# Two subtractions, two score banks and the output rows reordered in a two-layer graph network

### What does this kernel compute?

```python
def _gat_heads(x, adj, W, a):                     # dense graph attention
    Wh = jnp.einsum('bnf,hfo->bhno', x, W)
    e = f1[:, :, :, None] + f2[:, :, None, :]     # f1, f2: Wh times the halves of a
    e = jnp.where(e > 0, e, LEAKY_ALPHA * e)
    e = jnp.where(adj[None, None] > 0, e, NEG_INF)
    return jnp.einsum('bhnm,bhmo->bhno', softmax(e), Wh)

def _L0_gnn_ref(x, ...):                          # 4 heads of 256, then one of 256
    h = elu(_gat_heads(x, adj, W_heads, a_heads))
    out = elu(_gat_heads(concat_heads(h), adj, W_out[None], a_out[None])[:, 0])
    y = jnp.maximum(out @ w1 + b1, 0.0) @ w2 + b2 + out
    return (y - mean(y)) / jnp.sqrt(var(y) + LN_EPS) * ln_gamma + ln_beta

def _L1_gnn_ref(h, ...):                          # 8 heads of 32, masked by adj
    attn = softmax(jnp.where(mask, -jnp.inf, q @ k^T * scale))
    return (attn @ v) @ Wo.T + bo

x = layernorm(x + _L0_gnn_ref(x, ...))            # x: 64 graphs, 128 nodes, 256 features, float32
x = layernorm(x + _L1_gnn_ref(x, ...))
```

### Which lines change?

Four things are done. VectorE forms the feed-forward block's low part directly behind the sum y2, ahead of the row statistics of y2. The two score products of stage A exchange their PSUM banks. The low part of graph 1's heads is subtracted on VectorE, at the start of the next iteration, instead of on GpSimd. ScalarE writes the output rows behind the copy of v instead of near the end of the iteration; on GpSimd the small operations that lead to them now precede the `x1b` sum. The diff, with moved blocks shown once:

```diff
-    ("add_scores_0", "b5", "A", "leaky_0"), ("add_scores_1", "b6", "A", "leaky_1"),
+    ("add_scores_0", "b6", "A", "leaky_0"), ("add_scores_1", "b5", "A", "leaky_1"),
...
+        gat_low = [pool_done["gat_low_0"], dve_done["gat_low_1"]]
...
-                    pe.wait_ge(pool_done[f"gat_low_{b}"], n_b)
+                    pe.wait_ge(gat_low[b], n_b)
...
                         .then_inc(act_done["v_ready"], 1)
+                if E:
+                    par = g["E"].base % 2
+                    act.wait_ge(pool_done["shift2_ready"], n_e)
+                    if g["E"].base >= 2:
+                        act.wait_ge(stored[par], g["E"].half().times(16).value())
+                    for b in range(G):
+                        a = act.activation(out_s[:, par, b], y2[:, par, b], ACT.Identity, bias=shift2[:, b:b + 1],
+                                           scale=rstd2[:, b:b + 1])
+                    a.then_inc(act_done["out_ready"], 1)
                 if D:
                     act.wait_ge(pe_done["x1_t_done"], n_d)
...
                 if A:
-                    for b in range(G):
-                        pool.wait_ge(gat_high[b], n_a)
-                        pool.tensor_tensor(gat_gp[1][:, b].rearrange("p k n -> p (k n)"), gat_g[:, b, :],
-                                           gat_gp[0][:, b].rearrange("p k n -> p (k n)").bitcast(F32), ALU.subtract)\
-                            .then_inc(pool_done[f"gat_low_{b}"], 1)
+                    pool.wait_ge(act_done["gat_high_0"], n_a)
+                    pool.tensor_tensor(flat(gat_gp[1][:, 0], "k n"), gat_g[:, 0, :], flat(gat_gp[0][:, 0], "k n").bitcast(F32),
+                                       ALU.subtract).then_inc(pool_done["gat_low_0"], 1)
...
                     dve.tensor_tensor(y2[:, par], at("proj")[:].rearrange("p (b n) -> p b n", b=G), x1b[:, par],
                                       ALU.add).then_inc(dve_done["y2_ready"], 1)
-                    dve.wait_ge(dve_done["y2_ready"], n_e)
-                    row_stats(y2[:, par], stats2, dve_done["y2_stats"])
                 if D:
                     dve.wait_ge(act_done["hid_high"], n_d)
                     dve.tensor_tensor(flat(hid_p[1][:], "k b n"), flat(hid[:], "k b n"),
                                       flat(hid_p[0][:], "k b n").bitcast(F32), ALU.subtract).then_inc(dve_done["hid_low"], 1)
+                if B:
+                    dve.wait_ge(dve_done["gat_high_1"], n_b)
+                    dve.tensor_tensor(flat(gat_gp[1][:, 1], "k n"), gat_g[:, 1, :], flat(gat_gp[0][:, 1], "k n").bitcast(F32),
+                                      ALU.subtract).then_inc(dve_done["gat_low_1"], 1)
+                if E:
+                    dve.wait_ge(dve_done["y2_ready"], n_e)
+                    row_stats(y2[:, g["E"].base % 2], stats2, dve_done["y2_stats"])
```

More of the change, by code:

```diff
@@ L272, in build @@
                         "gat2_ready gat2_low qk_rec_ready_0 qk_rec_ready_1 qk_norm_0 qk_norm_1 "
-                        "gat_ready_0 gat_ready_1 gat_high_1 mha_t_low y2_ready y2_stats y2_mv")
+                        "gat_ready_0 gat_ready_1 gat_high_1 gat_low_1 mha_t_low y2_ready y2_stats y2_mv")
         pool_done = sems("xb_ready vare_ready rstd_ready vare1_ready rstd1_ready vare2_ready rstd2_ready "
-                         "shift2_ready minus_mean2 x1b_ready h_ready gat_low_0 gat_low_1")
+                         "shift2_ready minus_mean2 x1b_ready h_ready gat_low_0")
         gat_high = [act_done["gat_high_0"], dve_done["gat_high_1"]]
+        gat_low = [pool_done["gat_low_0"], dve_done["gat_low_1"]]
         x_landed = [ctx.enter_context(nc.semaphore(f"x_landed_{i}")) for i in range(2)]
@@ L820, in body @@
                                    bias=-1.0).then_inc(act_done["gat2_exp"], 1)
[L821 to L825, removed]
-                    for b in range(G):
-                        a = act.activation(out_s[:, par, b], y2[:, par, b], ACT.Identity, bias=shift2[:, b:b + 1],
-                                           scale=rstd2[:, b:b + 1])
-                    a.then_inc(act_done["out_ready"], 1)
                 if B:
@@ L882, in body @@
                                       pool_done["rstd1_ready"], n_d)
[L883 to L888, removed]
                 if E:
@@ L898, in body @@
                     pool.tensor_tensor(shift2[:], minus_mean2[:], rstd2[:], ALU.mult).then_inc(pool_done["shift2_ready"], 1)
-                if A:
-                    for b in range(G):
-                        pool.wait_ge(gat_high[b], n_a)
-                        pool.tensor_tensor(gat_gp[1][:, b].rearrange("p k n -> p (k n)"), gat_g[:, b, :],
-                                           gat_gp[0][:, b].rearrange("p k n -> p (k n)").bitcast(F32), ALU.subtract)\
-                            .then_inc(pool_done[f"gat_low_{b}"], 1)
+                if D:
+                    par = g["D"].base % 2
+                    pool.wait_ge(dve_done["x1_ready"], n_d)
+                    for b in range(G):
+                        p = pool.tensor_tensor(x1b[:, par, b], x1[:, b], bo_r[:], ALU.add)
+                    p.then_inc(pool_done["x1b_ready"], 1)
+                if A:
+                    pool.wait_ge(act_done["gat_high_0"], n_a)
+                    pool.tensor_tensor(flat(gat_gp[1][:, 0], "k n"), gat_g[:, 0, :], flat(gat_gp[0][:, 0], "k n").bitcast(F32),
+                                       ALU.subtract).then_inc(pool_done["gat_low_0"], 1)
             iterations(pool, body)
```

### Where does the old version spend its time?

The page is one execution under the profiler, slowest core; times in us unless marked ns, Lnnn a source line. Parts: engine busy times, 40 slices in busy tenths (PEclk is TensorE's granted clock), DMA queues, the critical chain, the costliest instruction groups (busy, mean ns, idle before and its releaser), DMA issues.

```text
span 1204.5 us, 26519 instructions
## 1 busy us (share of the span) xinstructions
PE 1137.2 (94%) x9910; PEld 1041.8 (86%) x9944; DVE 843.8 (70%) x1679; ACT 884.4 (73%) x2701; POOL 450.0 (37%) x528
## 2 busy tenths in 40 slices
PE   6889999999999999999999999999999999999874
PEld 5878998988999898899989889899888989988764
DVE  2566776777767677776767786777777677777653
ACT  4557777777777777777777778777778877777664
POOL 1433344333334333343433434343343434334331
PEclk9999999999999999999999999999999999999978
DMA  7000000000000000000000000000000000000000
GB/s 254 19 18 19 1 29 10 18 27 27 27 26 26 2 24 26 26 26 26 26 0 26 26 26 26 26 26 0 26 26 26 26 26 20 6 26 19 19 11 27
DMA packets 27857, 32.30 MB, mean 27 GB/s; under 512 B 2686, under 2 KB 23426, under 8 KB 27562
## 3 DMA queue, kind: packets, MB, share of 16 engines
q1 hardware_dynamic: 27184, 31.47, 8.4%
q10 hardware_dynamic: 634, 0.31, 0.1%
HBM read 23.38 MB, written 8.39 MB: 26 GB/s over the span
## 4 chain that ended last, share of the span: by engine, by line
PE 68%; DVE 20%; ACT 6%; issue 5%; POOL 0%; DMA 0%; DVEq 0%; ACTq 0%; POOLq 0%
PE b L379 27%; PE d L379 15%; PE d L559 10%; DVE qk_max L975 6%; PE d L533 4%; DVE add_p L964 3%; PE b L625 3%; PE b L646 3%; PE b L522 2%; ACT out_s L827 2%; DVE gat_gp_low L1132 2%; DVE add_max L967 2%; DVE stats L934 2%; DVE hid_p_low L990 2%; DVE shared L984 1%
## 5 line engine op out<-in xcount | busy, mean ns | idle before, releaser
L902 POOL TENSOR_TENSOR gat_gp_low<-gat_g,gat_gp_high 128x1024 fp32r<-128x1024 f32 x64 | 152.8, 2388 | 270.1 <-ACT gat_gp_high L791 197.4
L707 ACT ACTIVATE qk_p<-d,qk_max 128x128 f32<-128x128 f32 x512 | 179.6, 415 | 2.5 <-DVE qk_max L975 2.5
L717 ACT ACTIVATE wh<-d 128x1024 f32<-128x1024 f32 x64 | 65.7, 1026 | 111.1 <-PE d L379 111.1
L379 PE MATMUL b<-wo_w_high,gat_gp_high 128*128 128x258 f32 x512 | 145.2, 284 | 1.9 <-DVE add_p L964 1.9
L379 PE MATMUL b<-wo_w_low,gat_gp_high 128*128 128x258 f32 x512 | 144.6, 283 | 0.0
L379 PE MATMUL b<-wo_w_high,gat_gp_low 128*128 128x258 f32 x512 | 144.1, 281 | 0.0
L679 ACT ACTIVATE add_p<-add_p,add_max 128x128 f32<-128x128 f32 x256 | 99.8, 400 | 53.4 <-DVE add_max L967 53.4
L559 PE MATMUL d<-add_pt,wh 128*128 128x128 f32 x1024 | 128.8, 279 | 3.2 <-ACT wh L717 3.2
L707 ACT ACTIVATION_READ_ACCUMULATOR qk_p<-d,qk_max 128x1 f32 x512 | 130.6, 255 | 0.0
L559 PEld LDWEIGHTS d<-add_pt,wh 128*128 128x128 f32 x1024 | 120.2, 193 | 10.6 <-issue 9.9
L853 POOL TENSOR_TENSOR vare<-mv,eps 128x2 f32<-128x2 f32 x96 | 47.7, 497 | 217.8 <-DVE mv L941 217.8
(11 more groups left out here) (185 smaller groups left out, 3552.7 us busy)
## 6 DMA issues: line engine op xcount, KB each, us to landing
x_in<-in_xT SPq DMA_DIRECT2D x32, 256.0 KB, 3.2
x_res<-in_x SPq DMA_DIRECT2D x32, 256.0 KB, 3.3
out_x<-out_s SPq DMA_DIRECT2D x32, 256.0 KB, 2.2
gat_g<-in_W_headsT SPq DMA_DIRECT2D x1, 1024.0 KB, 5.3
wh<-in_W_heads SPq DMA_DIRECT2D x2, 512.0 KB, 7.5
qk_p<-in_W_outT SPq DMA_DIRECT2D x1, 1024.0 KB, 10.3
shared<-in_W_out SPq DMA_DIRECT2D x1, 1024.0 KB, 12.7
qk_pt<-in_w SPq DMA_DIRECT2D x2, 256.0 KB, 8.9
```

The lines of the kernel that those rows point to most:

```text
L379: mm = pe.matmul(dst, lhs[a][k], rhs[b][k], start=(k == 0 and i == 0), stop=(k == n - 1 and i == 2))
L707: a = act.activation(qk_p[:, r, ob, b, :], at(f"qk_scores_{half}")[:, j * P:(j + 1) * P], ACT.Exp, bias=mx[:, j:j + 1], accum_out=sums[:, ...
L717: a = act.activation(wh[:, b, :], at(f"wh_{b}")[:], ACT.Copy, bias=1.0)
L902: pool.tensor_tensor(gat_gp[1][:, b].rearrange("p k n -> p (k n)"), gat_g[:, b, :], gat_gp[0][:, b].rearrange("p k n -> p (k n)").bitcast( ...
```

### How long did it take before?

| | |
|---|---|
| median of 3 runs | 1207.85 us (1207.56 to 1212.94) |
| profiled execution | 1206.25 us, span 1204.5 us |
| TensorE matmul busy | 1137.2 us, 94% |
| VectorE busy | 843.8 us, 70% |
| ScalarE busy | 884.4 us, 73% |
| GpSimd busy | 450.0 us, 37% |
| granted TensorE clock, mean | 0.989 of full speed |

### What happened to the run time?

Run time went down by 2.3%.

The changed kernel took 1180.93 us (median of 4 runs, 1179.08 to 1181.34) against 1207.7 us: a ratio of 0.9768, 95% interval 0.9737 to 0.98, or about 27 us. The profiled execution's span fell from 1204.5 to 1179.3 us.

What follows compares the result with a forecast made beforehand. The prediction took TensorE to bind, busy for 94% of the span. From 1207.85 us it took 17 us for the wait at the hidden low part and 3 us for the bank exchange: 1188 us, range 1180 to 1196.

Steps and rivals of the forecast that it cites:

- the size of the stop: TensorE's wait for the hidden low part at the second feed-forward product: 18.0 us over 30 iterations, to go whole, about 17 us.
- Two reasons why the low part comes earlier: On VectorE: low part formed ahead of y2's statistics, 0.75 us earlier; second attention layer's subtraction freed from GpSimd's, some 0.6 us.
- The new order: On VectorE, the hidden low part goes ahead of the row statistics of y2 and so lands 0.75 us earlier.
- GpSimd's relief: With graph 1's subtraction gone from GpSimd, some 0.6 us comes off the chain leading to VectorE's block.
- The added work fits: Graph 1's subtraction on VectorE, about 1.23 us, fits closely behind the hidden low part, where VectorE idled for 1.8 us.
- The feared way to a slower kernel: Graph 1's subtraction comes too late for the second wh2 product; TensorE waits 1.2 us there: about 1226 us; chance slower 0.03.
- The bank exchange: First score product freed from the k bias: up to 0.2 us per iteration, counted as 0.1 us, 3 us in all.
- The output rows cost nothing: The output rows move into an idle stretch of ScalarE and should cost nothing.

### Why was the prediction right in its mechanism and short in its size?

The main cause of the outcome is that TensorE no longer stops ahead of the second feed-forward product. From the start of the transposes to that product it took 1.18 us per iteration before and 0.36 us after. That is 0.82 of the 0.98 us that an iteration lost (35.28 to 34.30 us), over 28 full iterations. With only VectorE's hidden low part moved ahead of the row statistics, the iteration fell to 34.51 us and the kernel by 21 us.

- **The step that failed: the size of the stop.** The prediction took the wait rows at their word, 18.0 us over 30 iterations, "about 0.6 us each", and so 17 us. Measured from start to start the stop was 0.82 us. The wait row of the matmuls counts idle time only from the modelled end of the last transpose, and that end reaches about 0.25 us into the stop. The trace of the kernel before had the size in another row: the idle time of the weight loads ahead of the float32 products formed in three parts was 31.5 us in 38 waits, and 7.5 us in 8 after, which is 24.0 us less in place of the 17 us. TensorE's busy time fits: it fell from 1137.2 to 1130.5 us, though the matmuls are the same and the trace of before lacks 34 of them.
- The Trainium skill says in "Perfetto Trace Analysis", Identifying the Most-Contended Engine, that the matmuls' busy share is no good measure of how close a kernel is to roofline (the chip's limit), because pipelined instructions look smaller in the trace, and it names the busy share of the weight loads as a better one. The trace agrees in part: the loads took 1041.8 us before and 1043.3 after, and their share rose from 86% to 88%, while the matmuls' busy time fell by 6.7 us, since here the stops had made the matmuls look larger, not smaller.
- **Two reasons why the low part comes earlier.** Right, and each was shown alone. The new order was priced at 0.75 us and gave 0.78 (step 1.18 to 0.40 us). GpSimd's relief was priced at 0.6 us and gave 0.58: with only graph 1's subtraction moved to VectorE, the second layer's subtraction fell from 1.27 to 0.69 us, the step from 1.18 to 0.60 us, and the kernel took 0.9836 of the time before. They don't add: 0.78 and 0.58 us together are more than the 0.82 us that there was to gain. In the whole change the low part now lands 0.61 us before TensorE starts on it.
- GpSimd's subtraction started at 630.84 us and ended at 633.21; VectorE's started at 632.49 and ended at 633.76, 0.55 us behind GpSimd's end, about the 0.59 us by which such a subtraction holds up the next one in the changed kernel (622.47 to 623.06 us). Overlap alone does not do it: at 631.00 us, inside the same GpSimd subtraction, VectorE ran an operation of the same size that reads one of its two inputs from PSUM, and it took 0.69 us there and 0.69 us in the changed kernel. The Trainium skill says in "SBUF — State Buffer", SBUF: two separate sides, that GpSimd and a VectorE operation with two SBUF inputs hold a shared pair of ports as an exclusive lock, and that the one that starts second blocks until the first is done. By that rule VectorE waits until 633.21 us, and the trace agrees within 0.04 us.
- **The added work fits.** Right: graph 1's subtraction took 1.22 us (1.23 predicted) and ended 0.98 us before the product that needs it. The feared way to a slower kernel, that TensorE waits there, did not come about.
- **The bank exchange: 3 us.** Short: the exchange lets the first score product start without waiting for the k bias to leave its bank, and was priced at 0.1 us per iteration out of "up to 0.2"; the step from the last attention product to the next masks lost 0.18 us, or 5 us. What the prediction did not say is that this depends on the rest. The exchange alone left the iteration at 35.28 us and the time unchanged (ratio 1.0016, 0.9995 to 1.0036), since TensorE waited longer for the hidden low part instead. With that wait gone, putting the banks back costs the whole 0.18 us per iteration (34.30 to 34.48 us).
- **The output rows cost nothing.** Not tried alone. With the whole change every step outside the two above has its old length within 0.012 us. The kernel with only the low part moved reached a step of 0.40 us with the output rows in their old place, so they are no large part of the gain.

The terms as measured are 28 x 0.82 = 23.0 us and 28 x 0.18 = 5.0 us, where the prediction had 17 and 3. Filling and run-down together gave back about 2 us in the profiled run.

### What carries over to other kernels?

Price a stop of TensorE from start to start, against an iteration or a place where it does not stop: the idle time in the matmul rows left out 0.25 us of each, and a stop of 0.24 us did not show there at all. The rows of the weight loads showed more of both: about 0.80 of the 0.82 us, and 0.20 of the 0.24 us. When several causes feed one wait, their gains are capped by the wait and do not add; and a gain ahead of a wait that another engine ends is worth nothing until that wait is gone. An instruction that takes twice as long as others of its shape (1.27 against 0.67 us) may be waiting inside its duration: look at what GpSimd runs at that moment.

### What did the runs show of the hardware?

VectorE's subtraction was held up by GpSimd's; I had not expected the same contention in the other direction. GpSimd's two sums for `xb` together took 1.88 us before, where they overlapped VectorE's subtraction and its work on the scores, and 1.43 us after, where they start at another time:

```profile
633.17 1.88 POOL L872 TENSOR_TENSOR xb<-x_res,beta_r 128x256 f32<-128x256 f32 x2
```

```profile
612.36 1.43 POOL L873 TENSOR_TENSOR xb<-x_res,beta_r 128x256 f32<-128x256 f32 x2
```

The first of these rows is of the kernel before, the second of the changed kernel, both from GpSimd's timeline. GpSimd's spans are rough in the profile, but the pair took 1.87 to 1.89 us in 31 of 32 iterations before and 1.42 to 1.44 us in 30 of 32 after. With only graph 1's subtraction moved to VectorE it took 1.43 us as well, and with only the hidden low part moved ahead it stayed at 1.88 us, so the shorter time comes with that subtraction's leaving GpSimd. That the cause is contention with VectorE is argued from the overlap and was not tried by itself.
